# A memset ahead of every scatter, instead of every second one, in a four-layer graph network kernel

## The chip, the core and the metric

The kernel runs on one core of one Trainium2 chip. The metric is the device time of one execution in microseconds (us). One engine writes matmul results into PSUM (TensorE, PE in the profile), one does elementwise work (VectorE, DVE), one activations (ScalarE, ACT), and GpSimd (POOL) here issues small indirect DMAs. SyncE (SP) issues the large DMAs.

## The reference

Four graph layers, each with a layer norm and ReLU before it and added back to `x` behind it, over 3125 nodes of 256 features and 103125 edges sorted by `dst`. Only the edges and the first two layers matter for what follows:

```python
h = jnp.maximum(_layernorm(x, axis=-1), 0.0)
x = x + _L0_gnn_ref(h, W1, W2, b, src, dst)     # message from src to dst, segment_sum over dst
h = jnp.maximum(_layernorm(x, axis=-1), 0.0)
x = x + _L1_gnn_ref(h, edge_index, edge_weight, W, b, W1, b1, W2, b2)   # weighted, over the same edges
x = x + _L2_gnn_ref(...)                        # unweighted, both directions
x = x + _L3_gnn_ref(...)                        # attention over the edges
```

`segment_sum` adds a row per edge into the row of its destination node.

## The kernel before

The kernel turns the edge list into a dense table and then works with matmuls. `table` in device memory has one cell per pair of nodes (padded to 3200 by 3200), and each cell holds two floats: how many edges join the pair, and the sum of their weights. It is built in three steps that overlap.

SP clears the table with 25 large transfers. VectorE, TensorE and ScalarE merge edges that fall on the same cell (`dedupe`), 128 x 128 edges at a time, and leave for every edge an address (`idxT`) and a pair of values (`valT`), 128 edges to a column. There are `EC` = 806 columns, in order of destination. POOL then writes them: an unrolled loop over columns with one indirect DMA each (line 377), which scatters 128 cells of two floats. Eight columns form a group; there are 101 groups (0 to 100), and the semaphores `scat0` and `scat1` count the landed scatters of even and odd groups. The helper `finish(g)` waits until group `g` has landed and adds one to `done` (line 360). It is called for the group before from inside the next one: behind the column at place 6 of a group (before group 98) or at place 2 (the last three).

Ahead of some columns POOL first zeroes a scratch tile, `rest`, of 128 x 256 floats (line 375). Nothing reads this tile. A semaphore also called `rest` makes each such memset wait for the memset before it. The constants that decide which columns have one are `FIRST_CODE` = 28 and `LATER_CODE` = 112 (line 38).

The consumer is a loop over 25 tiles of 128 destination nodes. For tile `k` SP reads `need[k]`, the number of groups that hold any edge of that tile, waits until `done` has that value (line 329) and then loads the tile's rows of the table into `tk` (line 331). TensorE transposes them (line 857), the first thing it does for the tile, and multiplies them with the node features (line 789). Counted from the edge list, tiles 15 to 24 need 66, 70, 75, 79, 83, 87, 91, 95, 100 and 101 groups; `done` reaches these from POOL's program at columns 534, 566, 606, 638, 670, 702, 734, 766, 802 and behind the last column, 805. So the order in which SP, TensorE, ScalarE and VectorE work follows the tiles, and POOL's runs beside it and is tied to it by `done` alone. Layers 1 to 3 follow behind the 25th tile and use what this loop stored.

Of the kernel before, what the change touches and what calls it, by code (L numbers as in the profile page):

```python
# [37 lines left out]
FIRST_CODE, LATER_CODE = 28, 112  # L38
# [144 lines left out]
def phase_edges_and_l0(nc, sem, sb, a):  # L183
# [7 lines left out]
    with ctx:  # L191
# [147 lines left out]
        @block.gpsimd  # L339
        def _(eng):  # L340
            n = [0]

            def do(ins):
                n[0] += 1
                ins.then_inc(sem("pool"), 1)
            do(eng.memset(sent, -1.0))
            do(eng.memset(ident[:, :], 0.0))
            do(eng.memset(zbb[:, :], 0.0))
            do(eng.memset(eps[:, :], LN_EPS))
            eng.wait_ge(sem("pool"), n[0])  # L350
            eng.memset(zero, 0.0).then_inc(sem("zero"), 1)
            eng.memset(xs[:, NT - 1, :], 0.0).then_inc(sem("zero"), 1)
            do(eng.affine_select(out=ident[:, :], in_=ident[:, :], compare_op=ALU.not_equal, fill=1.0,
                                 base=0, pattern=[[-1, P]], channel_multiplier=1))
            eng.wait_ge(sem("pool"), n[0])
            eng.tensor_copy(identb[:, :], ident[:, :]).then_inc(sem("const"), 1)

            def finish(g):
                eng.wait_ge(sem(f"scat{g % 2}"), sum(16 * min(GS, EC - GS * h) for h in range(g % 2, g + 1, 2)))
                eng.sem_inc(sem("done"), 1)  # L360
            late, rests = 20, 0
            for g in range(NGS):
                if GS * g % P == 0:
                    eng.wait_ge(sem("cols"), GS * g // P + 1)
                if g < late:
                    tiles = eng.value_load(clr[0:1, g:g + 1], min_val=1, max_val=NT)
                    eng.wait_ge(sem("cleared"), tiles)
                    eng.sem_inc(sem("pass"), 1)
                elif g == late:
                    eng.wait_ge(sem("cleared"), NT)  # L370
                for c in range(GS * g, min(EC, GS * g + GS)):
                    if c < FIRST_CODE or c >= LATER_CODE and c % 2:
                        if rests:
                            eng.wait_ge(sem("rest"), rests)
                        eng.memset(rest[:, :], 0.0).then_inc(sem("rest"), 1)  # L375
                        rests += 1
                    eng.indirect_dma_start(out=table, out_offset=bass.IndirectOffsetOnAxis(idxT[:, c:c + 1], 0),  # L377
                                           in_=valT[:, c, :], in_offset=None).then_inc(sem(f"scat{g % 2}"), 16)
                    if g and c == GS * g + (6 if g < NGS - 3 else 2):
                        finish(g - 1)  # L380
            finish(NGS - 1)
# [1928 lines left out]
```

## Time and profile before

| | us |
|---|---|
| median of 3 runs | 2142.67 (2142.05 to 2144.15) |
| the profiled execution, its own time | 2142.67 |
| its span, first to last instruction | 2139.0 |
| POOL busy | 970.2, of it 808.7 in 806 indirect DMAs and 123.5 in 375 memsets |
| PE busy | 1853.0 |
| DVE busy | 1346.7 |

The span is the time between the first and the last instruction of the trace, and 3.7 us of the execution's time lie around it. A row of an indirect DMA on POOL is the time in which POOL makes it, not the time until its data has landed. Idle time ahead of an instruction stands in brackets with what ended it; `issue` there says that the profile shows nothing that the engine waited for.

### The profile page before, as it was taken

How to read it: one execution, taken by the hardware profiler on the slowest of the kernel's cores; microseconds unless marked ns; L12 is line 12 of the kernel's file. 1: busy time of each engine (PE TensorE's matmuls, PEld its weight loads, DVE VectorE, ACT ScalarE, POOL GpSimd, SP SyncE). 2: the span in 40 equal slices, each digit the busy share in tenths (PEclk: the TensorE clock that was granted, in tenths of full speed). 3: DMA queues.
4: the chain of work that ended last, by engine and by line, in shares of the span. 5: the costliest groups of instructions: out<-in, count | busy, mean ns of one | idle time of the engine just before them, and what ended most of it. 6: DMA issues, size and time to landing. Idle time of an engine off the chain costs nothing. (4 is left out here: it accounts for less than half of the span.)

```text
span 2139.0 us, 22811 instructions
## 1 busy us (share of the span) xinstructions
PE 1853.0 (87%) x7229; PEld 1146.6 (54%) x7239; DVE 1346.7 (63%) x2027; ACT 484.3 (23%) x639; POOL 970.2 (45%) x1216
## 2 busy tenths in 40 slices
PE   5589947779999999985577599999889999999996
PEld 1168712237777777754455456778753444434443
DVE  7987858873555555542223265665587788878877
ACT  1000020005555555532233234200240000000000
POOL 1888788888788788788788400000032000000000
PEclk9755578989999999997788799999899999999998
DMA  7788860005777776653434332487235555656544
GB/s 280 318 331 330 330 254 17 9 1 194 247 246 246 245 247 242 242 185 130 165 136 165 134 142 77 153 299 222 92 98 162 162 156 167 186 162 181 169 138 124
DMA packets 339271, 394.90 MB, mean 185 GB/s; under 512 B 114448, under 2 KB 320634, under 8 KB 326267
## 3 DMA queue, kind: packets, MB, share of 16 engines
q1 hardware_dynamic: 220297, 306.93, 41.2%
q10 hardware_dynamic: 93110, 86.22, 12.2%
q0 software_dynamic: 25792, 0.88, 1.1%
q8 instruction: 35, 0.57, 0.1%
q14 instruction: 37, 0.30, 0.0%
HBM read 221.43 MB, written 172.51 MB: 184 GB/s over the span
## 5 line engine op out<-in xcount | busy, mean ns | idle before, releaser
L377 POOL DMA_INDIRECT table<-valT,idxT x806 | 808.7, 1003 | 219.3 <-issue 217.6
L2028 PE MATMUL psum<-wgt,big 128*65 128x384 f32 (+4 forms) x1600 | 531.2, 494 | 9.6 <-DVE wgt L1979 9.5
L1979 DVE SCALAR_TENSOR_TENSOR wgt<-ratio,l3q,fcj 128x768 f32<-128x768 f32 (+4 forms) x442 | 408.2, 948 | 92.8 <-PE psum L2028 82.4
L2028 PEld LDWEIGHTS psum<-wgt,big 128*65 128x65 f32 x1600 | 219.5, 138 | 312.1 <-issue 283.2
L789 PE MATMUL psum<-hx,region 128*128 128x257 f32 x1250 | 300.3, 389 | 5.4 <-DVEq L577 5.0
L789 PE MATMUL psum<-region,g 128*128 128x512 f32 (+1 forms) x672 | 270.2, 548 | 1.0 <-DVE big L592 1.0
L592 DVE TENSOR_TENSOR big<-big,psum 128x512 f32<-128x512 f32 (+1 forms) x325 | 209.8, 665 | 86.7 <-PE psum L789 86.1
L789 PEld LDWEIGHTS psum<-hx,region 128*128 128x128 f32 x1250 | 234.5, 196 | 35.9 <-DVEq L577 5.4
L857 PE MATMUL psum<-ident,tk 128*128 128x128 f32 x625 | 104.1, 304 | 112.1 <-DMA tk<-table 111.6
L789 PEld LDWEIGHTS psum<-region,g 128*128 128x128 f32 x672 | 122.2, 191 | 118.6 <-issue 112.5
L731 ACT ACTIVATE region<-psum 128x512 f32<-128x512 f32 (+1 forms) x175 | 87.7, 549 | 368.7 <-PE psum L857 368.7
L1005 POOL PARTITION_ALL_REDUCE edges<-edge x1 | 0.5, 515 | 368.2 <-DVEq L1382 368.2
L789 PE MATMUL psum<-tk,hx 128*128 128x100 bf16 x806 | 144.2, 357 | 23.3 <-DVE tk L535 23.3
L857 PEld LDWEIGHTS psum<-ident,tk 128*128 128x128 f32 x625 | 98.0, 207 | 119.0 <-DMA tk<-table 113.1
L1090 PE MATMUL psum<-l2both,l2z 128*128 128x512 f32 (+1 forms) x700 | 147.5, 372 | 3.3 <-DVE l2z L1271 3.3
L375 POOL MEMSET rest<- 128x256 f32 x375 | 123.5, 329 | 48.2 <-issue 48.0
L450 DVE TENSOR_TENSOR big<-psum,big 128x2048 bf16<-128x2048 f32 x56 | 127.7, 2290 | 26.0 <-ACT psum L705 21.4
L789 PEld LDWEIGHTS psum<-tk,hx 128*128 128x128 bf16 x806 | 116.3, 144 | 51.1 <-DVE tk L535 23.6
L1090 PEld LDWEIGHTS psum<-l2both,l2z 128*128 128x128 f32 x700 | 128.1, 189 | 22.2 <-DVE l2z L1271 4.1
L1237 DVE TENSOR_TENSOR l2both<-l2m 128x2560 fp32r<-128x2560 bf16 (+1 forms) x35 | 88.8, 2538 | 65.3 <-PE psum L1090 65.0
L789 PE MATMUL psum<-big,identb 128*128 128x512 bf16 x216 | 67.6, 440 | 60.5 <-DVE big L450 60.1
L1903 ACT ACTIVATE oT<-psum 65x768 f32<-65x768 f32 (+4 forms) x18 | 12.4, 740 | 451.1 <-PE psum L2028 451.1
(220 smaller groups left out, 1596.9 us busy)
## 6 DMA issues: line engine op xcount, KB each, us to landing
table<-tk SPq DMA_DIRECT2D x25, 3200.0 KB
fcj<-counts SPq DMA_DIRECT2D x125, 384.0 KB, 3.5
tk<-table SPq DMA_DIRECT2D x25, 1664.0 KB, 14.1
counts<-region ACTq DMA_DIRECT2D x25, 1600.0 KB
tk<-table SPq DMA_DIRECT2D x25, 1536.0 KB
fcj<-counts SPq DMA_DIRECT2D x46, 448.0 KB, 3.8
counts_t<-region ACTq DMA_DIRECT2D x25, 800.0 KB
counts_b<-region ACTq DMA_DIRECT2D x25, 800.0 KB
```

Source lines behind the costliest of these rows:

```text
L375: eng.memset(rest[:, :], 0.0).then_inc(sem("rest"), 1)
L377: eng.indirect_dma_start(out=table, out_offset=bass.IndirectOffsetOnAxis(idxT[:, c:c + 1], 0), in_=valT[:, c, :], in_offset=None).then_inc ...
L450: eng.tensor_tensor(out, kbp[:, s, :].unsqueeze(1).unsqueeze(1).to_broadcast([P, 2, SB, P]), overlap(win[:, s, :, SB * m:SB * m + P]), ALU ...
L592: eng.tensor_tensor(part, part, more, ALU.add).then_inc(sem("af"), 1)
L731: eng.activation(cs[:, 4 * g:4 * g + w, :].rearrange("p j d -> p (j d)"), pC[:, g % 3, 0:w * P], ACT.Copy)\
L789: mm = lambda o, l, r_, st, sp: eng.matmul(o, l, r_, start=st, stop=sp, skip_group_check=True)
L857: last = eng.transpose(pC[:, g % 3, o:o + P], tk[:, s, j, :, 0], ident[:, :])
L1090: mm = lambda o, l, r_, st, sp: eng.matmul(o, l, r_, start=st, stop=sp, skip_group_check=True)
L1237: eng.tensor_tensor(all_of(both[:, n % 2, :, :, :]), all_of(ca[n % NB]), all_of(cb[n % NB]), ALU.add).then_inc(s_("sum"), 1)
L1903: last = eng.activation(oT[0:FW, u, 0:nb * n].rearrange("p (b n) -> p b n", b=nb), acc[p % 2][u][0:FW, 0:nb, 0:n], ACT.Copy)
L1979: eng.scalar_tensor_tensor(out=wgt[:, n % NW, u, 0:w], in0=rb[:, 2 * i + u, t0 * P:t0 * P + w], scalar=qs[:, k, 2 * i + u:2 * i + u + 1], ...
L2028: last = eng.matmul(acc[p % 2][u][0:FW, b, 0:hi - lo], ftx[:, k, 2 * i + u, :], wgt[:, n % NW, u, lo:hi], start=k == 0, stop=k == NT - 1, ...
```

## The change

The memset was ahead of all columns below 28 and of the odd ones from 112 on: 28 and 347, or 375. Now it is ahead of all columns from 112 on: 28 and 694, or 722. Each of the 347 new memsets waits on the semaphore `rest` as the others do.

```diff
                 for c in range(GS * g, min(EC, GS * g + GS)):
-                    if c < FIRST_CODE or c >= LATER_CODE and c % 2:
+                    if c < FIRST_CODE or c >= LATER_CODE:
                         if rests:
                             eng.wait_ge(sem("rest"), rests)
                         eng.memset(rest[:, :], 0.0).then_inc(sem("rest"), 1)
                         rests += 1
```

POOL's program from column 112 on, before. `x2` stands for two in a row, `TENSOR_LOAD clr` and `ISA` are the reading of how far the table must be cleared for the next group:

```order
L377 DMA table<-valT,idxT 10343168x2
L375 MEMSET rest 128x256
L377 DMA table<-valT,idxT 10343168x2 x2
L375 MEMSET rest 128x256
L377 DMA table<-valT,idxT 10343168x2 x2
L375 MEMSET rest 128x256
L377 DMA table<-valT,idxT 10343168x2 x2
L375 MEMSET rest 128x256
L377 DMA table<-valT,idxT 10343168x2
```

The same group of eight columns in the changed kernel:

```order
L375 MEMSET rest 128x256
L377 DMA table<-valT,idxT 10343168x2
L375 MEMSET rest 128x256
L377 DMA table<-valT,idxT 10343168x2
L375 MEMSET rest 128x256
L377 DMA table<-valT,idxT 10343168x2
L375 MEMSET rest 128x256
L377 DMA table<-valT,idxT 10343168x2
```

A memset now stands between every two scatters. The other place is the end of POOL's loop, with the waits in brackets (`scat1` or `scat0` is the wait of `finish`, which the next instruction carries). Before:

```order
L375 MEMSET rest 128x256 [waits rest]
L377 DMA table<-valT,idxT 10343168x2 x2
L375 MEMSET rest 128x256 [waits scat1,rest]
L377 DMA table<-valT,idxT 10343168x2 x2
L375 MEMSET rest 128x256 [waits rest]
L377 DMA table<-valT,idxT 10343168x2
L191 UNCONDITIONAL_BRANCH [waits scat0]
```

The changed kernel:

```order
L377 DMA table<-valT,idxT 10343168x2
L375 MEMSET rest 128x256 [waits scat1,rest]
L377 DMA table<-valT,idxT 10343168x2
L375 MEMSET rest 128x256 [waits rest]
L377 DMA table<-valT,idxT 10343168x2
L375 MEMSET rest 128x256 [waits rest]
L377 DMA table<-valT,idxT 10343168x2
L191 UNCONDITIONAL_BRANCH [waits scat0]
```

The wait of `finish(99)` stays behind column 802, ahead of the memset of column 803. The other engines' programs are as they were.

## Rows read from the trace of the kernel before

**Rows 1.** Busy time in two stretches: us, busy (x instructions), PEclk, DMA share, GB/s
```profile
600.00:650.00 50.00, 50.00 (x223) 37.45 (x222) 24.23 (x59) 28.61 (x30) 41.24 (x56) 1.00 0.68 235
1100.00:1150.00 50.00, 28.43 (x115) 20.85 (x115) 13.59 (x31) 14.39 (x15) 41.47 (x55) 0.79 0.37 132
```

**Rows 2.** Waits of PE and of SP's queue: us in total, times, longest us
```profile
PE psum L857 <- DMA tk<-table: 111.6, 7, 23.9
...
SPq L329 <- POOLq L360: 178.4, 7, 33.5
```

**Rows 3.** Timeline of PE, first transposes of tiles 3, 4 and 22: start, us
```profile
547.65 1.59 PE L857 MATMUL psum<-ident,tk 128*128 128x128 f32 x12
...
574.48 1.59 PE L857 MATMUL psum<-ident,tk 128*128 128x128 f32 x12
...
1155.62 2.83 PE L857 MATMUL psum<-ident,tk 128*128 128x128 f32 x12 [15.10 <-DMA tk<-table]
```

**Rows 4.** Timeline at the end of the scatter: column 799, the load, tile 23's transposes
```profile
1199.34 0.95 POOL L377 DMA_INDIRECT table<-valT,idxT  x1 [0.17 <-issue]
...
1201.71 0.86 SPq L331 DMA_DIRECT2D tk<-table  x2
...
1208.38 1.98 PE L857 MATMUL psum<-ident,tk 128*128 128x128 f32 x8 [23.92 <-DMA tk<-table]
```

**Rows 5.** Timeline of POOL, columns 1 and 21, a memset ahead of each
```profile
60.44 0.96 POOL L377 DMA_INDIRECT table<-valT,idxT  x1 [0.17 <-issue]
...
89.49 0.96 POOL L377 DMA_INDIRECT table<-valT,idxT  x1 [0.17 <-issue]
```

**Rows 6.** Timeline of POOL, column 226, columns 231 to 233, column 336
```profile
395.20 0.96 POOL L377 DMA_INDIRECT table<-valT,idxT  x1 [0.30 <-issue]
...
402.09 0.96 POOL L377 DMA_INDIRECT table<-valT,idxT  x1 [0.17 <-issue]
403.36 0.96 POOL L377 DMA_INDIRECT table<-valT,idxT  x1 [0.30 <-issue]
404.31 0.33 POOL L375 MEMSET rest<- 128x256 f32 x1
404.81 0.97 POOL L377 DMA_INDIRECT table<-valT,idxT  x1 [0.17 <-issue]
...
544.98 0.96 POOL L377 DMA_INDIRECT table<-valT,idxT  x1 [0.30 <-issue]
```

**Rows 7.** The two lines of POOL: duration in ns, least, median, most
```profile
L377 POOL DMA_INDIRECT table<-valT,idxT x806: 954/959/2658, 58.6 to 1207.5; - x162
...
L375 POOL MEMSET rest<- x375: 311/329/621, 57.8 to 1207.0; 128x256 f32 x188
```

**Rows 8.** Timeline, a stretched scatter (column 118) beside VectorE's work
```profile
246.31 1.49 POOL L377 DMA_INDIRECT table<-valT,idxT  x1 [0.30 <-issue]
246.88 0.49 DVE L532 TENSOR_TENSOR tk<-hx 128x650 bf16<-128x650 bf16 x1
```

**Rows 9.** Timeline of POOL, columns 225, 337, 449, 561, 673, 785
```profile
393.94 0.96 POOL L377 DMA_INDIRECT table<-valT,idxT  x1 [1.36 <-issue]
...
550.17 0.96 POOL L377 DMA_INDIRECT table<-valT,idxT  x1 [3.90 <-issue]
...
709.04 0.96 POOL L377 DMA_INDIRECT table<-valT,idxT  x1 [6.46 <-issue]
...
868.83 0.97 POOL L377 DMA_INDIRECT table<-valT,idxT  x1 [7.11 <-issue]
...
1025.91 0.96 POOL L377 DMA_INDIRECT table<-valT,idxT  x1 [4.58 <-issue]
...
1180.33 0.96 POOL L377 DMA_INDIRECT table<-valT,idxT  x1 [1.41 <-issue]
```

**Rows 10.** DMA engines' busy tenths in 40 slices of 681 to 708, and of 1105 to 1150
```profile
DMA  9999980000000000000896798895969999998969
...
DMA  0779999990000000009985787539500000000000
```

## The prediction

> **What bounds the kernel now.** I read four views in this order. First, busy time by stretch: at 600 to 650 PE is busy all the time, at full clock, and at 1100 to 1150 it is busy for 28.4 of 50 us at a clock of 0.79, while POOL does the same in both, 41.2 and 41.5 us [rows 1]. So the loop over tiles has two parts with different limits. Second, the waits. PE waited for the load of `tk` 7 times, 111.6 us in all, and SP, which issues it, waited 7 times for POOL's count, 178.4 us in all [rows 2]. Third, PE's timeline: while PE sets the pace a tile takes 574.48 - 547.65 = 26.83 us, and by tile 22 it starts behind an idle stretch of 15.10 us [rows 3]. The seven waits are tiles 17 to 23. Fourth, the end of the scatter: SP issued the load of tile 23 at 1201.71, which is 1.42 us behind the end of column 799 (1199.34 + 0.95), the last column of the 100 groups that this tile needs, and PE began at 1208.38 behind 23.92 us of idleness [rows 4]. What follows, the rest of tile 23, tile 24 and layers 1 to 3, hangs on that moment. From column 112 to column 799 POOL is therefore on the path without slack: every microsecond it loses there comes out at the end, until something else limits tile 23, and the idleness of 23.92 us says that nothing else was near.
>
> **The change, part by part.** It removes nothing. It adds 344 memsets ahead of or among columns 112 to 799 (the even ones), and 3 behind. No other engine's program changes.
>
> *Price of one.* A memset lasts 0.329 us in the middle [rows 7]. It does not cost that much, since a scatter behind another starts 0.30 us after it, and with a memset between them the memset starts at once and the scatter follows 0.17 us behind it [rows 6]. What counts is the distance between starts. With a memset ahead of each column: (89.49 - 60.44) / 20 = 1.4525 us per column [rows 5]. With one ahead of every second: (544.98 - 395.20) / 110 = 1.3616 us, or 2.7233 for a pair [rows 6]. The plain column is thus 2.7233 - 1.4525 = 1.271 us, and a new memset costs 1.4525 - 1.271 = 0.182 us. The bounds: its own length, 0.329, if nothing of the gap were taken over, and nothing, if something else set the distance. Rows 5 are just the pattern of the changed kernel, memset and wait included, in a stretch of this very trace, so I take 0.182. The wait on the previous memset is in it: that memset ended a scatter earlier.
>
> *Where it is hidden.* Until about column 120 VectorE's bf16 work for the degrees stretches some scatters, 1.49 us beside that work at column 118 [rows 8] against 0.96. The columns move at VectorE's beat there, and five of the new memsets (112 to 120) can vanish in it. If they don't, they cost 5 x 0.182 = 0.9 us. I count 344 - 5 = 339: 339 x 0.182 = **61.7 us**.
>
> *The stops of the scatter.* At columns 225, 337, 449, 561, 673 and 785, which is every 112th, the gap is not 0.17 but 1.36, 3.90, 6.46, 7.11, 4.58 and 1.41 us, 24.8 in all [rows 9]. The distance counts scatters, not instructions: it is 112 with 56 memsets in between, so there will again be six, at the same columns but at other times. The short ones come when the DMA engines are nearly idle, the long ones when a tile's transfers fill them: 702.6 lies in the dense second half of a tile's transfers, and in a tile that POOL holds up there are long empty stretches between the load and the stores, and behind them [rows 10]. I place each by its phase, the time since the start of the tile that PE is at, 26.83 us apart from 574.48 on. 225 stays in a quiet stretch, 1.4. 337 begins at 546.3, phase 25.5; 108 new memsets move it to 566, phase 18.4, and 561 had phase 18.9 and 449 phase 20.8: from 3.9 to about 6.5. 449 moves from 702.6 by 29.8 and 2.6 to 735.0, phase 26.4, near that of 337 before: from 6.5 to about 4.0. 561 moves from 861.7 by about 40 to 902, when tile 15, begun at 574.48 + 11 x 26.83 = 869.6, has finished its transfers and tile 16 waits for column 566: from 7.1 to about 1.8. 673 and 785 keep their distance from the columns that release a load (670 and 766), hence about 4.6 and 1.4. The sum is 19.7, that is **5.1 us less**. Between six of the shortest (8.2) and six of the longest (42.7) this term could be from -16.6 to +17.9 us.
>
> *What the delay does downstream.* While PE sets the pace, nothing. Tile 15 needs column 534, which comes near 825 before and 863 after, still ahead of 869.6. Tile 16 needs column 566: 868.83 + 5 x 1.36 = 875.6 before, about 911 after, and PE is ready for it at 896.4. So tiles 16 to 23 wait, one more than before. In the waits the clock falls as it does already, and tile 23 begins at the low clock in both kernels, so nothing is added. The load of tile 23 still goes out when column 799 has landed. Tile 24 needs all columns, six more than tile 23; tile 23's own 26.8 us of work cover these and their 3 new memsets (0.5 us).
>
> *Two rules weighed.* The row of an indirect DMA ends 1.42 us before the load that waited for it. The Trainium skill (Perfetto Trace Analysis, section "DMA Instruction — SWDGE (GPSIMD)") says that such a row ends when descriptors are generated, not when data has moved. The trace agrees, with those 1.42 us. By the row's end alone the sum would be the same; by landings it would grow by up to 5.7 us if column 799 landed as late as the longest stop. The memsets' lengths reach from 0.311 to 0.621 us with a median of 0.329 [rows 7]. The Trainium skill (SBUF — State Buffer, section "Who interferes with whom") says that VectorE in a two-port mode and GpSimd hold a port pair exclusively, the loser fully blocked. By that rule each new memset may block or be blocked; by the rows a typical one loses 0.018 us, 6 us over 344, and that is mostly in the 0.182 already. Where VectorE would be blocked instead, it has slack: 24.2 of 50 us busy [rows 1].
>
> **Sum.** 61.7 - 5.1 = +56.6 us on the profiled execution, whose own time 2142.67 (span 2139.0 and 3.7 around it) is also the median: 2142.67 + 56.6 = **2199.3 us**, 2.6% slower.
>
> **Rivals.**
> 1. *The stops come out otherwise.* The mechanism is the forecast's, but the phases that I guessed are wrong, so that the stops sum to 8.2 or 42.7: 2142.67 + 61.7 - 16.6 = 2187.8, or 2142.67 + 61.7 + 17.9 = 2222.3. For it: a shift of some microseconds moves a stop in or out of a transfer.
> 2. *The whole memset counts.* If the gap of 0.30 stayed, 339 x 0.329 = 111.5, less 5.1: 2249.1. Rows 5 speak against it.
> 3. *Not slower: the scatter is limited by something else and the spacing helps it.* If the distance of columns were set by VectorE's work or the DMA engines, as until column 120, the new memsets would lie inside it and cost nothing, and thinner scatters would find shorter stops: 2142.67 - 16.6 = 2126.1. It decides from the point at which each odd-even pair takes 2.9 us without the second memset; it takes 2.72, with scatters of 0.96, and POOL is as busy in loaded stretches as in emptier ones [rows 1, 6, 7]. So it can hardly be.
> 4. *The count is not what holds tile 23.* Then nothing changes, 2142.7. Only an SP held for another reason could do this, and its longest waits for POOL (33.5 us) stand against it [rows 2].
>
> **How the numbers follow.** The forecast, stops within 10 us of my sum, has 0.72. Rival 1, beyond that, 0.18; rival 2 or something between, 0.04; rival 3, 0.02; rival 4, 0.02; the last 0.02 is for what I don't see. For the range I leave out the far ends of rival 1 and all others: 2186 to 2216. A measurement of this kernel tells 0.2%, 4.3 us, from no change. Slower than that: 0.95; within it: 0.03; faster: 0.02.
>
> **What would show each step.** Memsets: 722. Distance of columns in a quiet stretch: 1.45 us; anything near 1.6 is rival 2, near 1.36 rival 3. Columns 225, 337, 449, 561, 673 and 785 with stops of 1.4, 6.5, 4.0, 1.8, 4.6 and 1.4 us. PE's waits for `tk`: 8 instead of 7, from tile 16, and 15.1 us at tile 22 growing to about 18 (16 new memsets to a tile's 32 columns). Column 799 at 1199.34 + 56.6 = 1256, tile 23's transposes at 1265, and from there to the end the same as before, 2139.0 - 1208.4 = 930.6 us. The prediction is wrong if that last stretch changes by more than 2 us, if the stops fall on other columns, or if tile 23's load goes out more than 2 us behind column 799.

## The result and the profile after

| | before | after |
|---|---|---|
| median, us | 2143.41 (4 runs, 2142.05 to 2145.80) | 2203.73 (4 runs, 2201.77 to 2205.61) |
| the profiled execution, its own time | 2142.67 | 2199.41 |
| its span | 2139.0 | 2195.9 |
| POOL busy | 970.2 | 1085.4 |

The changed kernel is slower: the ratio is 1.0284, with a 95% interval of 1.0268 to 1.0301. The profiled execution is 56.7 us slower than that of before, where 56.6 were forecast. The forecast as a ratio (1.0264) lies just under the interval, the time of 2203.7 inside the range.

The busy time by stretch, with the columns of [rows 1]:

```profile
600.00:650.00 50.00, 50.00 (x217) 36.70 (x217) 24.25 (x58) 28.62 (x30) 44.21 (x70) 1.00 0.67 239
...
1100.00:1150.00 50.00, 28.73 (x115) 20.99 (x115) 12.79 (x29) 14.55 (x15) 44.30 (x69) 0.76 0.37 132
```

POOL is busier in both (44.2 and 44.3 against 41.2 and 41.5) and does less with it: 70 instructions are 35 scatters, where 56 were 37. PE's part is as before: full in the first stretch, 28.7 us in the second.

The waits of PE and of SP's queue, which answer to [rows 2]:

```profile
PE psum L857 <- DMA tk<-table: 168.3, 10, 29.1
...
SPq L329 <- POOLq L360: 254.4, 9, 38.7
```

PE waits 56.7 us more for the table, 168.3 against 111.6, and it is this wait alone that grew. Of its ten times nine are at the start of a tile; the tenth, 0.53 us, is for the second part of tile 23's load. SP waits for POOL's count 9 times, not 7.

PE's timeline, the first transposes of tiles 15, 16 and 22 (compare [rows 3]):

```profile
870.15 2.27 PE L857 MATMUL psum<-ident,tk 128*128 128x128 f32 x12 [2.47 <-DMA tk<-table]
...
917.41 1.98 PE L857 MATMUL psum<-ident,tk 128*128 128x128 f32 x8 [18.63 <-DMA tk<-table]
...
1212.73 2.83 PE L857 MATMUL psum<-ident,tk 128*128 128x128 f32 x12 [17.13 <-DMA tk<-table]
```

POOL catches up with PE at tile 15, two tiles earlier than before. The end of the scatter, which answers to [rows 4], is column 799, the load it releases and tile 23:

```profile
1257.38 0.96 POOL L377 DMA_INDIRECT table<-valT,idxT  x1 [0.17 <-issue]
...
1260.41 0.86 SPq L331 DMA_DIRECT2D tk<-table  x2
...
1267.02 2.83 PE L857 MATMUL psum<-ident,tk 128*128 128x128 f32 x12 [25.99 <-DMA tk<-table]
```

Column 799 starts 1257.38 - 1199.34 = 58.0 us later, the load 58.7, tile 23's transposes 58.6. From there to the end of the span it is 2195.9 - 1267.0 = 928.9 us, where it was 930.6. So the change of time is made before column 799, 58.0 us of it; 0.7 us are added between that column and the load, and 1.7 us are taken back behind tile 23's first transpose.

The load goes out 1260.41 - 1258.34 = 2.07 us behind the end of column 799's row, where before it was 1.42. In the order of POOL's program the count for it is raised behind column 802, yet in the kernel before the load left at 1201.71 and column 802's row begins only at 1203.31. The count therefore runs ahead of the rows, and a row's place in the program doesn't tell when the count is raised.

POOL's timeline in a quiet stretch, columns 226 and 336 (compare [rows 6]), and at columns 225, 337, 449, 561, 673 and 785 (compare [rows 9]):

```profile
409.40 0.96 POOL L377 DMA_INDIRECT table<-valT,idxT  x1 [0.17 <-issue]
...
570.00 0.97 POOL L377 DMA_INDIRECT table<-valT,idxT  x1 [0.17 <-issue]
```

```profile
407.95 0.96 POOL L377 DMA_INDIRECT table<-valT,idxT  x1 [1.17 <-issue]
...
575.56 0.96 POOL L377 DMA_INDIRECT table<-valT,idxT  x1 [4.27 <-issue]
...
740.16 0.95 POOL L377 DMA_INDIRECT table<-valT,idxT  x1 [1.17 <-issue]
...
904.97 0.96 POOL L377 DMA_INDIRECT table<-valT,idxT  x1 [1.17 <-issue]
...
1072.47 0.96 POOL L377 DMA_INDIRECT table<-valT,idxT  x1 [4.56 <-issue]
...
1237.04 0.95 POOL L377 DMA_INDIRECT table<-valT,idxT  x1 [1.78 <-issue]
```

The distance is (570.00 - 409.40) / 110 = 1.460 us, against 1.362. The stops are at the same columns, and three of the six are at 1.17 us, shorter than any of the six before. The 58.0 us at column 799 are made up as follows, from the starts of the columns in the two traces:

| part | us |
|---|---|
| columns 122 to 799 without the six stops: 672 distances, 979.7 - 915.8 | +63.9 |
| the six stops, from start to start: 21.9 - 32.6 | -10.7 |
| up to the start of column 121: 255.84 - 251.00 | +4.8 |
| sum | +58.0 |

In the first row are 339 new memsets, so one cost 0.188 us.

### The profile page after: what moved, and what is told of

Its sections match the earlier page's. It is cut to its first block and busy times, and to the rows that moved or that the text cites. A ratio compares the mean times of both kernels' runs of the same rounds, so it can differ in the third digit from the quotient of the medians.

```text
span 2195.9 us, 23174 instructions
## 1 busy us (share of the span) xinstructions
PE 1857.6 (85%) x7239; PEld 1148.2 (52%) x7239; DVE 1346.7 (61%) x2027; ACT 485.3 (22%) x639; POOL 1085.4 (49%) x1563
## 5 line engine op out<-in xcount | busy, mean ns | idle before, releaser
L375 POOL MEMSET rest<- 128x256 f32 x722 | 237.0, 328 | 48.2 <-DVEq L490 47.7
L857 PE MATMUL psum<-ident,tk 128*128 128x128 f32 x625 | 105.9, 307 | 168.9 <-DMA tk<-table 168.3
```

The lines of the kernel that those rows point to most:

```text
L857: last = eng.transpose(pC[:, g % 3, o:o + P], tk[:, s, j, :, 0], ident[:, :])
```

## The experiments

The theory to be tested (A): POOL's scatters are on the path from the first column to column 799, no delay of POOL is made up or hidden, and a memset costs what it adds to the distance of two scatters. The main rivals: that delay counts only where PE waits for POOL; that VectorE's work hides it until column 121; that stops and not memsets make the difference; and a memset whose price follows another law. Eleven runs follow, eight with an edit and three that repeat a kernel. Each diff below is against the kernel before.

**No memset from column 112 on.**

```diff
-                    if c < FIRST_CODE or c >= LATER_CODE and c % 2:
+                    if c < FIRST_CODE:
```

> No memset from column 112 on (347 fewer than before, 694 fewer than after). Theory A (POOL's scatters are on the path without slack, and a memset costs what it adds to the distance of two scatters, 0.182 to 0.188 us): the distance of columns is 1.27 us everywhere, 344 memsets up to column 799 are gone, which is 63 to 65 us less, and the stops at every 112th column change the sum by up to 10 us either way: 2070 to 2090 us. PE would by its own pace begin tile 23 at 574.5 + 19 x 26.83 = 1084, and column 799 comes near 1137, so POOL still holds tile 23. Rival B (only stops and transfers count, the column distance is free): within 10 us of before, 2133 to 2153. Rival C (a scatter behind a scatter is slower than one behind a memset where many follow each other): the distance is over 1.27 us and the gain under 50 us. The stops: at 225, 337, ... again if they count scatters; elsewhere if they count instructions.

Measured: 2080.43 us, ratio 0.9712 (0.9696 to 0.9728). Column 799 starts at 1138.62, 60.7 us earlier, and the distance of columns outside the stops is 1.273 us. Theory A holds in the other direction too. Rival B fails by the time, some 50 us below the 2133 it allows, and rival C by the distance and the gain: the distance is the 1.271 that the prediction worked out for a plain column, and the gain is over 60 us. The stops, in POOL's timeline of this kernel (columns 225, 337, 449, 561, 673, 785):

```profile
385.70 0.96 POOL L377 DMA_INDIRECT table<-valT,idxT  x1 [1.69 <-issue]
...
529.24 0.95 POOL L377 DMA_INDIRECT table<-valT,idxT  x1 [1.69 <-issue]
...
679.82 0.96 POOL L377 DMA_INDIRECT table<-valT,idxT  x1 [7.92 <-issue]
...
824.31 0.96 POOL L377 DMA_INDIRECT table<-valT,idxT  x1 [1.68 <-issue]
...
974.62 0.96 POOL L377 DMA_INDIRECT table<-valT,idxT  x1 [7.79 <-issue]
...
1120.74 0.95 POOL L377 DMA_INDIRECT table<-valT,idxT  x1 [3.67 <-issue]
```

They stand at the same columns with no memset between them, with one in two columns and with one in each. So what they count does not include the memsets.

**The new memsets only below column 450.**

```diff
-                    if c < FIRST_CODE or c >= LATER_CODE and c % 2:
+                    if c < FIRST_CODE or c >= LATER_CODE and (c % 2 or c < 450):
```

> The new memsets only at the even columns 112 to 448 (169 of the 347), the pattern of before from 450 on. In that stretch PE sets the pace of the tiles and never waits for POOL. Theory A (no slack is lost or gained there, since POOL never waits for anyone): 169 x 0.182 to 0.188 = 31 to 32 us more than before, with the stops 20 to 42 us. Rival D (delay of POOL counts only where PE waits for it, from column 566 on): no more than 5 us.

Measured: 2169.74 us, ratio 1.0131 (1.0114 to 1.0147), 28 us more. Column 450 is 32.5 us late and column 799 still 26.0 (the stops at 561 and later were 6 us shorter in all). PE did not wait for POOL anywhere near these columns, before or with the change, and yet their delay came out at the end, but for what the shorter stops took back. Rival D falls: a lead of POOL over PE is no slack when POOL is to be waited for later.

**Memsets ahead of columns 28 to 111 as well.**

```diff
-                    if c < FIRST_CODE or c >= LATER_CODE and c % 2:
+                    if c < LATER_CODE or c % 2:
```

> The pattern of before from 112 on, and a memset ahead of each of the columns 28 to 111 as well, 84 more, all of them while VectorE's bf16 work stretches the scatters to 1.55 us a column. If such work sets the distance there, as the prediction had it for columns 112 to 120, they cost nothing: column 112 stays at 235.6 and the time within 5 us of before. If they cost 0.182 each also there: 15 us more. If each costs more, by colliding with VectorE's work as the five of after may have done (4.8 us lost between columns 111 and 121): 20 us or more.

Measured: 2163.9 us, ratio 1.0102 (1.0085 to 1.0118), 22 us more. Column 112 starts at 257.42 instead of 235.56: 21.9 us for 84 memsets, 0.26 each. VectorE's work does not hide them, and the third answer of the three holds. POOL beside VectorE in this kernel (columns 53, 56 and 58), start, us, instruction:

```profile
147.90 2.63 POOL L377 DMA_INDIRECT table<-valT,idxT  x1 [0.16 <-issue]
...
153.94 1.31 POOL L377 DMA_INDIRECT table<-valT,idxT  x1 [0.17 <-issue]
154.33 0.48 DVE L532 TENSOR_TENSOR tk<-hx 128x650 bf16<-128x650 bf16 x1
...
157.10 1.89 DVE L531 TENSOR_TENSOR hx<-hx 128x3328 bf16<-128x3328 bf16 x1 [0.83 <-PE psum L789]
...
157.19 2.64 POOL L377 DMA_INDIRECT table<-valT,idxT  x1 [0.16 <-issue]
158.91 0.49 DVE L532 TENSOR_TENSOR tk<-hx 128x650 bf16<-128x650 bf16 x1
```

And in the kernel before (columns 59 and 62):

```profile
153.18 1.62 POOL L377 DMA_INDIRECT table<-valT,idxT  x1 [0.30 <-issue]
153.88 0.49 DVE L532 TENSOR_TENSOR tk<-hx 128x650 bf16<-128x650 bf16 x1
...
157.82 1.62 POOL L377 DMA_INDIRECT table<-valT,idxT  x1 [0.30 <-issue]
158.53 0.49 DVE L532 TENSOR_TENSOR tk<-hx 128x650 bf16<-128x650 bf16 x1
```

A scatter of 0.96 us lasts 2.64 when VectorE's bf16 comparison of 1.89 us (line 531) starts just ahead of it. What fixes its end is VectorE's work: 157.19 + 2.64 is 0.43 us behind the end of the instruction of line 532 (158.91 + 0.49), and the scatters of 1.31 and 1.62 us end 0.42 to 0.44 us behind theirs, wherever they began. So the scatters do move at VectorE's beat here, as the prediction had it: in the kernel before, the instruction of line 532 comes back after 158.53 - 153.88 = 4.65 us, and three columns pass in a beat (157.82 - 153.18 = 4.64). With a memset ahead of each column, five pass in two beats (157.19 - 147.90 = 9.29), although three plain distances of 1.4525 us would fit into one. The beat did not hide the memsets, because fewer columns came to a beat. Why it is five in two and not another number is not shown.

**Short memsets, 128 x 1 floats, all 722.**

```diff
-                    if c < FIRST_CODE or c >= LATER_CODE and c % 2:
+                    if c < FIRST_CODE or c >= LATER_CODE:
...
-                        eng.memset(rest[:, :], 0.0).then_inc(sem("rest"), 1)
+                        eng.memset(rest[:, 0:1], 0.0).then_inc(sem("rest"), 1)
```

> All 722 memsets of after, but of 128 x 1 instead of 128 x 256 floats, which should last 0.10 us as the one on eps does. If the distance of two scatters is 0.96 of the scatter, the memset's length and 0.17: 0.96 + 0.10 + 0.17 = 1.23 us, shorter than the 1.27 without any memset, so from 112 to 799 687 x (1.36 - 1.23) = 89 us less than before, and about 2054 us with column 799 near 1110, if PE's pace does not bound first (1084 for tile 23). If the gap of 0.30 us behind a scatter is a fixed time until the next scatter can start and a memset only lies inside it: 1.27 us a column, the time of the kernel without memsets. If a memset costs the same at any length: 1.45 us, the time of after.

Measured: 2080.88 us, ratio 0.9718 (0.9702 to 0.9735), the time of the kernel without later memsets (2080.43). POOL's timeline:

```profile
599.95 0.96 POOL L377 DMA_INDIRECT table<-valT,idxT  x1 [0.19 <-issue]
600.91 0.11 POOL L375 MEMSET rest<- 128x1 f32 x1
601.21 0.96 POOL L377 DMA_INDIRECT table<-valT,idxT  x1 [0.19 <-issue]
```

0.11 of the memset and 0.19 of idleness are the 0.30 us that a scatter behind a scatter waits anyway. The second answer of the three holds: this memset fits into the gap and is free, with its semaphore.

**Half memsets, 128 x 128 floats, all 722.**

```diff
-                        eng.memset(rest[:, :], 0.0).then_inc(sem("rest"), 1)
+                        eng.memset(rest[:, 0:P], 0.0).then_inc(sem("rest"), 1)
```

(and the condition of the kernel after)

> All 722 memsets, of 128 x 128 floats, which should last 0.20 us as the one on ident does. If a scatter can start 0.30 us behind the one before it at the earliest, and otherwise 0.17 us behind the memset's end, a memset of length m costs m + 0.17 - 0.30: 0.07 us here, a column distance of 1.34 us, 687 x 0.07 = 48 us more than without memsets and 14 us less than before: about 2128. If instead a memset costs in proportion to its length: 0.182 x 0.20 / 0.33 = 0.11 a column, 76 us more than without memsets: 2156.

Measured: 2139.59 us (10 runs), ratio 0.998 (0.997 to 0.999).

```profile
600.29 0.96 POOL L377 DMA_INDIRECT table<-valT,idxT  x1 [0.16 <-issue]
601.26 0.22 POOL L375 MEMSET rest<- 128x128 f32 x1
601.64 0.96 POOL L377 DMA_INDIRECT table<-valT,idxT  x1 [0.17 <-issue]
```

The memset lasts 0.22, not 0.20, so the law gives 0.22 + 0.17 - 0.30 = 0.09 us. The distance is 1.352 us, 0.079 above that without memsets, which is the law within 0.01 and not the proportional 0.12. The time is 12 us above the 2128 expected: 687 x (0.079 - 0.07) = 6 us of it are the price, and the six stops were 38.2 us here against 30.3 in the kernel without later memsets.

**No memset at all.**

```diff
-                    if c < FIRST_CODE or c >= LATER_CODE and c % 2:
+                    if False:
```

> No memset of rest anywhere: beside those from column 112 on, the 28 ahead of columns 0 to 27 are gone too. Theory A: these 28 columns lie on the path as all others do, because a delay of POOL is never made up: 28 x 0.18 = 5 us less than the kernel without the later memsets (2080.4), so 2075, with 3 us either way for the stops. Rival: the work of VectorE until column 112 sets the distance there, and what is won ahead of it is lost in it again: 2080, no change.

Measured: 2077.68 us (5 runs, 2076.40 to 2078.00), ratio 0.9695 (0.9681 to 0.9708). It is the fastest of the kernels that compute the whole result. It gains 2.8 us on the one without later memsets, about half of the 5 expected, and the ranges of the two just overlap (2077.76 to 2082.81 there). In the traces column 27 starts 9.0 us earlier, of which 6.4 are left at column 112 and 6.2 at column 799, and what follows took 3.9 us longer in this execution. So VectorE's stretch took back 2.6 us of the lead: theory A, by which nothing of POOL's time is made up or hidden, does not hold to the letter there.

**Scatters of 64 and of 96 cells.** The pattern of memsets is that of before. These kernels leave out a half and a quarter of the edges, so their times stand for no usable kernel. The diff is that of 64 cells; the other has 96 in its place.

```diff
-bass.IndirectOffsetOnAxis(idxT[:, c:c + 1], 0), in_=valT[:, c, :]
+bass.IndirectOffsetOnAxis(idxT[0:64, c:c + 1], 0), in_=valT[0:64, c, :]
```

> The pattern of before, but each of the 806 scatters writes only 64 of its 128 cells, so half of the edges are left out of the table. It asks what the stops at every 112th scatter count. If they count scatters, they stay at 225, 337, 449, .... If they count what a scatter hands to the 16 DMA engines (8 cells and one closing write to each, 9; and 112 x 9 = 1008), a scatter of 64 cells hands over 5, and the stops come 1008 / 5 = about 201 scatters apart: three instead of six from column 225 on. The scatter itself may last less than 0.96 us; if it does, the time falls by 687 times the difference, until PE's pace (tile 23 at 1084) bounds.

> The pattern of before with scatters of 96 of the 128 cells, so a quarter of the edges are left out. With 64 cells there were no stops at all. If the stops need what 128 cells bring, there are none here either and the time minus the stops of before is near 2143 - 25, less 687 times what the scatter is shorter (0.96 to 0.89 us with 64 cells, so 0.03 us here): about 2095. If they count what is handed over to each DMA engine (6 cells and one closing write, 7), they come 1008 / 7 = 144 scatters apart.

Measured: 2073.0 and 2093.93 us, one execution each. POOL's timeline with 64 cells, columns 224 and 225:

```profile
382.10 0.89 POOL L377 DMA_INDIRECT table<-valT,idxT  x1 [0.30 <-issue]
382.98 0.34 POOL L375 MEMSET rest<- 128x256 f32 x1
383.48 0.90 POOL L377 DMA_INDIRECT table<-valT,idxT  x1 [0.17 <-issue]
```

Column 225 follows without a stop, and no other column from 129 on stops either, at 201, 403 or elsewhere. With 96 cells the six columns do not stop, but idleness of about 1 us is left at three others, 368, 488 and 608:

```profile
576.66 0.92 POOL L377 DMA_INDIRECT table<-valT,idxT  x1 [1.08 <-issue]
...
737.48 0.92 POOL L377 DMA_INDIRECT table<-valT,idxT  x1 [1.35 <-issue]
...
897.63 0.92 POOL L377 DMA_INDIRECT table<-valT,idxT  x1 [0.88 <-issue]
```

They are 120 columns apart, and the DMA engines' busy share just ahead of them is 0.96 to 1.05. At 248 and 728, one such step further on either side, the share is 0.01 and the gap is the ordinary 0.30. So a count goes on with 96 cells, in steps of 120 and not of the 144 guessed, and shows only where the DMA engines are full. Column 128 has 1.16 us of idleness with 96 cells and 1.20 with 64, and would be the first of these steps; POOL also waits there for VectorE's next columns, so its cause is open. The guess of 201 falls too. What is counted is not settled. The time with 96 cells is near that forecast for no stops, 2093.9 against 2095. A scatter lasts 0.96, 0.92 and 0.89 us with 128, 96 and 64 cells, so half of the cells save 7% of it. Between columns 27 and 112, beside VectorE's work, the shorter scatters gain next to nothing: 134.2, 133.5 and 133.6 us, again the beat.

**The same kernels again.** Two more executions of the changed kernel and one of the kernel before in the profile, without an edit.

> The changed kernel once more, unaltered. Its median, 2203.7, lies 4.3 us above its profiled execution, 2199.4. If the stops are what differs between executions (two of the six were at their floor of 2.46 us from start to start in that one, where 5 to 9 are also seen), the time minus the start of column 799 is again 942 to 945 us, the distance of columns 1.45 to 1.46, and a time above 2199.4 is matched by longer stops. If the distance of columns differs instead, the stops are the same and the 688 columns take longer.

> As the run before it, a third execution of the changed kernel in the profile.

> The kernel before once more. Its column 799 starts near 1199 again, the time minus that start is 942 to 945 us, and any difference from 2142.7 lies in the stops.

Measured: 2201.92, 2198.01 and 2144.96 us. The distance of columns outside the stops is 1.458, 1.457 and 1.458 us in the three executions of the changed kernel, while the six stops sum to 21.9, 26.2 and 21.9 and the first 122 columns take until 255.84, 253.16 and 254.63. So the stops do differ between executions of one kernel, and the distance of columns does not. One expectation missed by a little: 941.8 us follow column 799's start in one of them, where 942 to 945 was given. Another missed for the kernel before: it took 2.3 us more than in its first trace, and not in the stops (32.9 against 32.6) but behind column 799 (945.0 against 943.3). The three executions of the changed kernel in the profile all lie under its median of 2203.7, so why that is 4 us above the profiled execution is not settled.

**All kernels side by side**, from their profiled executions: distance is the mean of columns 122 to 799 outside the stops, and the last column is the time minus the start of column 799.

| kernel | memsets | distance | six stops | column 799 | time | rest |
|---|---|---|---|---|---|---|
| before | 375 | 1.363 | 32.6 | 1199.3 | 2142.7 | 943.3 |
| after | 722 | 1.458 | 21.9 | 1257.4 | 2199.4 | 942.0 |
| new ones below 450 only | 544 | 1.409 | 21.5 | 1225.4 | 2168.3 | 942.9 |
| 28 to 111 as well | 459 | 1.363 | 29.8 | 1220.7 | 2163.9 | 943.2 |
| half memsets | 722 | 1.352 | 38.2 | 1199.6 | 2142.8 | 943.1 |
| short memsets | 722 | 1.272 | 32.1 | 1136.3 | 2079.3 | 943.0 |
| none later | 28 | 1.273 | 30.3 | 1138.6 | 2080.0 | 941.4 |
| none | 0 | 1.273 | 27.9 | 1132.4 | 2077.7 | 945.3 |
| 96 cells | 375 | 1.332 | 8.6 | 1150.7 | 2093.9 | 943.2 |
| 64 cells | 375 | 1.300 | 8.3 | 1128.8 | 2073.0 | 944.2 |

The start of column 799 moves over 129 us, and what follows it stays within 4. This is the plainest evidence that POOL's scatter holds the end. With 96 and 64 cells the "six stops" are ordinary distances at the same columns.

## Why the prediction came out as it did

*The bound.* Right: tile 23 waits for column 799 and everything hangs on it. The second half of the statement, that a microsecond lost anywhere comes out at the end, was shown in the main by the kernel with the new memsets below column 450: 26.0 of its 32.5 us came out, and shorter stops took the rest. One of the prediction's own signs of being wrong came true by a hair: tile 23's load went out 2.07 us behind the end of column 799, where more than 2 was the mark. It is so in all three executions of the changed kernel (2.07, 2.07, 2.08), while it is 1.42 us without memsets there as in the kernel before, 1.67 with short ones and 1.86 with half ones. The step "still goes out when column 799 has landed" put this distance as unchanged; it grew by 0.65 us with the memsets that POOL has behind column 799, and the path from the landing to the count is not shown in more detail.

*The price of a memset.* The mechanism was right and the size 3% low: 0.188 us instead of 0.182, so 63.9 and not 61.7 for 339. The distance of 1.4525 was read in the 20 columns from column 1 on. From column 226 on after's is 1.454 to 1.463, with single distances of 1.6 us and more in which a scatter is lengthened. What lengthens them is not shown; it is not plainly the load of the DMA engines, whose busy share was 0.78 at 60 to 90 us in the kernel before, where the 1.4525 was read. The length law, 0.17 behind the memset but never less than 0.30 behind the scatter, gives prices of 0, 0.09 and 0.20 us for the three lengths that ran (0.11, 0.22, 0.33 us), and 0, 0.08 and 0.19 were measured.

*Memsets hidden up to column 121.* Wrong. The beat is there, but it does not swallow memsets: with one ahead of each column fewer columns come to a beat, and 84 more memsets in that stretch cost 0.26 us each. I also left the stop at column 113 out of the list of stops: it had 2.13 us before and 5.68 after. Together columns 0 to 121 lost 4.8 us, where I had 0. Of these 3.55 are the stop, from start to start, and 1.1 the other columns from 112 on. The stop's part differs from execution to execution: in the two later ones of the changed kernel column 113 starts 2.48 and 4.08 us behind column 112, against 6.97 here and 3.42 in the kernel before. POOL's timeline of after at the stop, where VectorE's work lies around it:

```profile
236.69 0.34 POOL L375 MEMSET rest<- 128x256 f32 x1
237.58 0.48 DVE L532 TENSOR_TENSOR tk<-hx 128x650 bf16<-128x650 bf16 x1
...
242.71 0.97 POOL L377 DMA_INDIRECT table<-valT,idxT  x1 [5.68 <-issue]
```

*The stops.* That their number and columns stay was right, and so was the direction. The size was off by a factor of two: -10.7 instead of -5.1. As gaps I had 1.4, 6.5, 4.0, 1.8, 4.6 and 1.4; they were 1.17, 4.27, 1.17, 1.17, 4.56 and 1.78. I gave column 449 the length that 337 had at a similar phase of its tile. The windows just ahead of the stops of 337, 449, 561 and 673 in the changed kernel (the last but one number is the DMA engines' busy share) show why that could not work:

```profile
569.50:571.00 1.50, 1.50 (x5) 0.76 (x4) 1.16 (x3) 0.00 (x0) 1.33 (x4) 1.00 1.06 435
737.20:738.70 1.50, 1.50 (x10) 1.30 (x9) 0.77 (x4) 0.29 (x1) 1.33 (x4) 1.00 0.02 1
902.00:903.50 1.50, 0.00 (x0) 0.00 (x0) 0.00 (x0) 0.00 (x0) 1.33 (x4) 0.50 0.02 1
1066.10:1067.60 1.50, 0.00 (x0) 0.00 (x0) 0.00 (x0) 0.00 (x0) 1.33 (x4) 0.50 0.96 402
```

With the engines idle (0.02) the stop is at its floor, and with them full it is above 4 us. Sizes between occur too: column 785 had 1.78 us here, and column 449 had 2.35 in a later execution of the same kernel. At 449 the last transfers of the tile had just ended: the busy share is 0.79 at 736 to 737 us and 0.05 from there. A phase that is 2 us off turns one into the other.

*Downstream.* Nine tiles wait, from 15 on, and not eight from 16 on. The step compared the start of column 534, put at 863, with PE's 869.6 and left out the load: it was issued at 863.20, tile 15's transposes followed 6.95 us later, at 870.15, and PE had been ready since 867.7. Column 534 itself started at 864.5. This had no effect on the end. The wait at tile 22 is 17.1 us, and about 18 were named. The rest behind tile 23's first transpose was 928.9 instead of 930.6 us, within the 2 us allowed.

*The sum.* 56.6 forecast and 56.7 in the profiled execution, but not for the reasons given alone: the early columns (+4.8) and the price (+2.2) were missed upwards, the stops (-5.6) and the rest behind column 799 (-1.3) downwards. The errors cancelled, and that is luck: the bound and the price carry the forecast to within some microseconds, not to 0.1. The other two executions of the changed kernel in the profile took 2201.92 and 2198.01 us, and the medians differ by 60.3.

## What to carry to other kernels

If a producer is waited for at the end of a long loop, its delays count also where it seems far ahead, here 26.0 of 32.5 us; ask at which tile it is first caught up with, and whether it ever gets that lead back. Price a small added instruction by the distance between its neighbours' starts, not by its length, for part of it may lie in a gap that is there anyway: here 0.33 us cost 0.19, 0.22 cost 0.08 and 0.11 cost nothing. And an instruction without a reader, in such a producer, is first to be tried without: all memsets out is 3.05% faster than the kernel before.

## What the hardware showed that was not expected

Scatters of 128 cells pause at column 113 and every 112 columns from there, whatever memsets lie between. From column 225 on the pause is 1.17 to 1.69 us of idleness with idle DMA engines (busy share 0.02) and up to 8.06 with busy ones (column 449 with short memsets). With 96 cells 0.88 to 1.35 us of idleness came at three columns 120 apart, with the DMA engines full; with 64 cells none comes from column 129 on.

A scatter on POOL (0.96 us) that starts while VectorE's bf16 comparison runs ends 0.42 to 0.44 us behind the end of the instruction that follows the comparison, in the rows shown above, and lasts up to 2.64 us there. So columns pass in whole numbers per beat of 4.65 us, three in the kernel before. It is otherwise when both start together: in the kernel before a comparison starts at 245.01 and a scatter at 245.04, the scatter keeps its 0.96 us and the comparison lasts 1.95 instead of 1.89.

And 0.30 us pass between the end of a scatter and the start of the next, which an instruction between them can use.
